# A fused layer-norm, attention and NF4 feed-forward kernel: opening with all tiles requested at once and another order of work

## What was changed

Tiles 8 to 15 are requested right behind tiles 0 to 7, each waiting only for the tile eight before it. In ScalarE's stream the normalisations, evacuations and casts of the opening stand in another order, two casts of one early group coming before the weights' and one behind; tiles 14 and 15 are normalised by VectorE. TensorE transposes tiles 14 and 15 between the two halves of step 0's first products. Unit 2's ramps all stand in steps 0 and 1, unit 3's in steps 2 and 3. The statistics of the second half begin in step 3, and five of the thirteen weight items of step 3 come before its last slot. The store of unit 0's weights comes after unit 1's casts.

```diff
-STAT_AT = {4: range(16, 22), 6: range(22, 27), 7: range(27, 32)}
+STAT_AT = {3: {0: 16, 3: 17}, 4: {0: 18, 1: 19, 2: 20, 3: 21, 4: 22}, 6: {k: 23 + k for k in range(6)}, 7: {1: 29, 2: 30, 3: 31}}
...
-NORM_DVE = [0, 1, 2, 3, 4, 8, 9, 10, 11] + list(range(16, 32))
-NORM_ACT = [5, 6, 7, 12, 13, 14, 15]
+NORM_DVE = [0, 1, 2, 3, 4, 8, 9, 10, 11, 14, 15] + list(range(16, 32))
+NORM_ACT = [5, 6, 7, 12, 13]
...
-RAMP_AT = {0: (1, 3, 16), 1: (2, 0, 8), 2: (2, 8, 16), 3: (3, 0, 16)}
+RAMP_AT = {0: (1, 3, 16), 1: (2, 0, 16), 2: (3, 0, 8), 3: (3, 8, 16)}
...
-W_CUT = {5: [0, 0, 0, 1, 2, 3, 5], 8: [0, 0, 0, 1, 2, 3, 8], 13: [0, 0, 0, 0, 0, 0, 13], 4: [0, 0, 0, 0, 0, 0, 4],
+W_CUT = {5: [0, 0, 0, 1, 2, 3, 5], 8: [0, 0, 0, 1, 2, 3, 8], 13: [0, 0, 2, 3, 5, 5, 13], 4: [0, 0, 0, 0, 0, 0, 4],
...
@@ sync: loads
-            for tt in range(8):
+            for tt in range(16):
+                if tt >= 8:
+                    sp.wait_ge(nat_in[tt - 8], 16)
                 load_nat(tt)
...
             sp.dma_start(dsc[DB - 1:DB, :], scl[1][0:1, :]).then_inc(sc_out, 16)
-            for tt in range(8, 16):
-                load_nat(tt)
...
-                if s == 3:
+                if s == 1:
                     load_stat(16)
                     load_stat(17)
@@ scalar: the opening
-            for n in range(8):
+            for n in range(4):
                 ramp(0, n)
...
-            for n in range(8, 16):
+            for n in range(4, 16):
                 ramp(0, n)
...
-            early_evac(0)
+            early_evac(0, (0,))
+            normal(12)
+            normal(13)
+            early_evac(0, (1,))
             early_highs(0)
             early_evac(1)
-            normal(12)
-            normal(13)
+            early_high(1, 0)
+            early_high(1, 1)
             for o in (0, 4, 5):
                 w_high(0, o)
+            early_high(1, 2)
             for tt in (8, 9):
                 for hh in (0, 1):
                     evac(tt, hh)
-            early_highs(1)
             early_evac(2)
-            normal(14)
-            normal(15)
+            early_high(2, 0)
+            early_high(2, 1)
             for o in (1, 3, 6, 2):
                 w_high(0, o)
+            early_high(2, 2)
...
-            early_highs(2)
             early_evac(3)
-            early_highs(3)
-            for tt in range(12, 16):
+            early_high(3, 0)
+            early_high(3, 1)
+            for tt in (12, 13):
                 for hh in (0, 1):
                     evac(tt, hh)
-
-            store_w(0)
+            early_high(3, 2)
+            for tt in (14, 15):
+                for hh in (0, 1):
+                    evac(tt, hh)
...
+            ramps_of(0, 0, 1)
             p1_copy(0)
-            ramps_of(0, 0, 2)
+            ramps_of(0, 1, 3)
             sil_a(0)
-            ramps_of(0, 2, 4)
+            ramps_of(0, 3, 4)
+            ramps_of(1, 0, 1)
             for o in W_ORDER:
                 w_high(1, o)
+            store_w(0)
             early_highs(5)
             p1_copy(1)
+            ramps_of(1, 1, 2)
             early_highs(6)
+            sil_a(1)
             early_highs(7)
-            sil_a(1)
-            ramps_of(1, 0, 4)
+            ramps_of(1, 2, 4)
...
+                if s == 3:
+                    for o in (0, 4, 5):
+                        w_high(2, o)
                 ramps_of(s, 0, 2)
...
                 if s == 3:
-                    for o in W_ORDER:
+                    for o in (1, 3, 6, 2):
                         w_high(2, o)
@@ vector: the opening
-            early_made(0)
             normal(8)
             normal(9)
-            for i in range(4):
-                w_item(0, i)
+            w_item(0, 0)
+            w_item(0, 1)
+            early_sums(0)
+            w_item(0, 2)
+            w_item(0, 3)
+            for g in range(NG):
+                early_low(0, g)
             early_made(1)
             for i in (4, 5, 6, 7, 9):
                 w_item(0, i)
-            normal(10)
-            normal(11)
+            for tt in (10, 11, 14, 15):
+                normal(tt)
@@ tensor
-                for tt in (6 + 2 * e, 7 + 2 * e) if e < 3 else (12, 13, 14, 15):
+                for tt in (6 + 2 * e, 7 + 2 * e):
                     half_tile(tt, 0)
                     half_tile(tt, 1)
...
-                            along(s)
+                            along(s, (0, 1))
+                            if s == 0:
+                                for tt in (14, 15):
+                                    half_tile(tt, 0)
+                                    half_tile(tt, 1)
+                            along(s, (2, 3))
```

More of the change, by code:

```diff
@@ L514, in load_blocks @@
                 n = x_number(c)
-                for tt in range(tp * 8, tp * 8 + 8):
+                for tt in range(tp * 8, tp * 8 + 8) if n else range(16, 32):
                     sp.wait_ge(xs_out[nat_slot(tt)], 16 * nat_use(tt) + 16)
@@ L630, in _ @@
                     load_scl(NU, 1)
-                if s == 3:
+                if s == 1:
                     load_stat(16)
                     load_stat(17)
-                for tt in STAT_AT.get(s, ()):
+                for tt in STAT_AT.get(s, {}).values():
                     if tt + 2 < 32:
@@ L896, in normal, with early_evac @@
                               scale=y[:, 1, i:i + 1]).then_inc(xn_act, 1)
-            def early_evac(e):
+            def early_evac(e, rows=(0, 1)):
                 if e >= 2:
@@ L902, in early_evac @@
                     act.wait_ge(eb_out[e % 2], 32)
-                for r in (0, 1):
+                for r in rows:
                     act.wait_ge(et_done, 2 * e + r + 1)
@@ L1413, in background @@
                     d_items(*DOWN_AT[s])
-                for tt in list(STAT_AT.get(s, ()))[slot:slot + 1]:
-                    stats(tt)
+                if slot in STAT_AT.get(s, ()):
+                    stats(STAT_AT[s][slot])
                 if s == ROOTS_AT and slot == 1:
@@ L1740, in _, with along @@
             BANK = {"p1": 0, "p2": 0, "p7": 1, "p4": 1, "p5": 2, "p3": 2}
-            def along(s):
+            def along(s, ks):
                 h, u, j = STEPS[s]
-                for k in range(4):
+                for k in ks:
                     for name in FIRST:
```

## What the kernel has to compute

```python
xn = _layernorm(x)                        # x: (4, 1024, 1024)
q = transpose(xn, (2, 0, 1))              # attention over the batch of 4, per column
prob = softmax(einsum('lnc,lmc->lnm', q, q) / 1024 ** 0.5)
s = xn + transpose(einsum('lnm,lmc->lnc', prob, q), (1, 2, 0))
Wg, Wu, Wd = (NF4[codes] * scales)        # (2752, 1024), (2752, 1024), (1024, 2752)
inter = silu(xn @ Wg.T) * (xn @ Wu.T)
g = silu(inter @ Wd.T)
out = x + s * g
```

## Baseline

| | |
|---|---|
| median of three runs | 2580.44 us |
| the profiled execution's own time | 2580.22 us |
| span of the profile | 2578.3 us |
| TensorE busy | 2426.9 us (94%) |
| VectorE busy | 1648.3 us (64%) |
| ScalarE busy | 995.1 us (39%) |
| TensorE idle before the products of line 1681 | 75.1 us |
| one ramp on ScalarE (line 730), mean | 1142 ns |
| TensorE busy from 0 to 100 us | 30.0 us |
| TensorE busy from 300 to 340 us | 39.9 us |

### Its profile

One profiled execution on the slowest core, in us unless ns is written; L12 is line 12 of the kernel. 1 busy time (PEld: TensorE's weight loads), 2 busy tenths in 40 slices (PEclk: granted clock), 3 DMA queues, 4 the chain that ended last, 5 costly groups with the idle time before them and its releaser, 6 DMA issues.

```text
span 2578.3 us, 30323 instructions
## 1 busy us (share of the span) xinstructions
PE 2426.9 (94%) x11214; PEld 1112.4 (43%) x11214; DVE 1648.3 (64%) x2864; ACT 995.1 (39%) x1263; POOL 84.0 (3%) x72
## 2 busy tenths in 40 slices
PE   2579899999998899999999999999999999999999
PEld 1334444444443344444444444444444444444444
DVE  6687877778888866777887887655531431431431
ACT  5777577666676533454444441211000000000001
POOL 0000000000000000000000000000001001011011
PEclk6789999999999999999999999999999999999999
DMA  6646576676666678555655654316877777767764
GB/s 228 200 144 216 188 226 193 198 228 206 202 224 197 221 256 294 200 195 185 212 208 192 216 179 160 130 67 244 345 303 277 283 291 291 294 265 293 315 265 159
DMA packets 171856, 579.52 MB, mean 225 GB/s; under 512 B 17633, under 2 KB 42897, under 8 KB 153917
## 3 DMA queue, kind: packets, MB, share of 16 engines
q1 hardware_dynamic: 136716, 289.21, 33.1%
q10 hardware_dynamic: 34992, 288.37, 29.7%
HBM read 388.76 MB, written 188.75 MB: 224 GB/s over the span
## 4 chain that ended last, share of the span: by engine, by line
PE 73%; DVE 10%; DMA 7%; issue 5%; ACT 3%; SPq 1%; POOL 0%; DVEq 0%; POOLq 0%; ACTq 0%
PE ps L1681 43%; PE ps L1821 30%; DMA isc<-arena 2%; DVE arena L1310 2%; DMA arena<-xnsc 2%; ACT arena L730 1%; DMA arena<-in_x 1%; DVE arena L1189 1%; DVE arena L1214 1%; DVE arena L1303 1%; PE ps L1638 1%; DMA arena<-in_gu 1%; DMA xsc<-arena 1%; ACT arena L915 1%; DVE arena L1480 0%
## 5 line engine op out<-in xcount | busy, mean ns | idle before, releaser
L1681 PE MATMUL ps<-arena 128*128 128x512 f16 x7152 | 1570.9, 382 | 75.1 <-DVE arena L1475 35.0
L1681 PEld LDWEIGHTS ps<-arena 128*128 128x128 f16 x7152 | 701.6, 98 | 931.7 <-issue 50.6
L1821 PE MATMUL ps<-arena 128*128 128x512 f16 x3696 | 797.9, 379 | 0.1
L730 ACT ACTIVATE arena<-arena,bias_t 128x1024 f32<-128x1024 f32 (+1 forms) x520 | 574.5, 1142 | 39.3 <-DMA arena<-in_gu 26.4
L1821 PEld LDWEIGHTS ps<-arena 128*128 128x128 f16 x3696 | 361.3, 98 | 436.6 <-issue 0.5
L1310 DVE TENSOR_TENSOR arena<-arena 128x512 f16<-128x512 f32 x364 | 249.0, 685 | 18.4 <-ACT arena L883 16.6
L1101 ACT ACTIVATE arena<-arena,e_d 128x512 f32<-128x512 f32 x48 | 34.6, 721 | 424.3 <-DVE arena L1603 219.4
L931 ACT ACTIVATE arena<-ps,gate_back 128x512 f32<-128x512 f32 x84 | 57.4, 683 | 361.3 <-PE ps L1681 361.2
L1303 DVE CAST arena<-arena 128x512 f16<-128x512 f32 x336 | 137.3, 421 | 56.5 <-DMA isc<-arena 49.4
L695 POOL TENSOR_TENSOR arena<-arena 128x512 f32<-128x512 f32 x64 | 82.0, 1290 | 2480.9 <-DMA arena<-in_xt 2176.6
L941 ACT ACTIVATE arena<-arena,gate_back 128x512 f32<-128x512 f32 x84 | 60.6, 721 | 253.7 <-DVE arena L1477 233.4
(11 more groups left out here) (110 smaller groups left out, 1098.4 us busy)
## 6 DMA issues: line engine op xcount, KB each, us to landing
isc<-arena SPq DMA_DIRECT2D x308, 256.0 KB, 2.4
arena<-wdsc ACTq DMA_DIRECT2D x28, 2816.0 KB, 10.2
arena<-isc ACTq DMA_DIRECT2D x28, 2816.0 KB, 18.0
arena<-xnsc SPq DMA_DIRECT2D x48, 1024.0 KB, 10.8
wsc<-arena ACTq DMA_DIRECT2D x21, 1792.0 KB, 6.6
arena<-in_x SPq DMA_DIRECT2D x48, 512.0 KB, 5.4
arena<-in_gu ACTq DMA_DIRECT2D x43, 512.0 KB, 4.3
wdsc<-arena SPq DMA_DIRECT2D x77, 256.0 KB, 2.1
```

Source lines behind the costliest of these rows:

```text
L730: a_.activation(buf, src, ACT.Prelu, bias=bias_t[:, i:i + 1], scale=scale, alpha=alpha).then_inc(ramps, 1)
L1681: ins = t_.matmul(ps[:, bank, :], wreg[:, b, w, wa, k, :], xreg[:, j, o, k, xa, :], start=start and (k, wa, xa) == (0, 0, 0), stop=stop an ...
L1821: ins = t_.matmul(ps[:, bank, :], ring_w[b][:, k, wa, g, :], ring_i[b][:, k, xa, :], start=first and (k, wa, xa) == (0, 0, 0), stop=r not ...
```

## On the chip

Run time went down by 1.3%.

The changed kernel took 2546.95 us (median of four executions, 2543.47 to 2553.62 us) against 2580.78 us before: ratio 0.9868 with a 95% interval of 0.9856 to 0.9881, 34 us less. Executed again, together with the experiments, it took 2549.17 us (2548.20 to 2551.29 us), ratio 0.9871 (0.9855 to 0.9887). The forecast was 2563 us (2555 to 2574): the direction held, the size was about half.

What follows compares the result with a forecast made beforehand. The opening was taken as bound by a chain through loads, VectorE and ScalarE. Gains of 10 + 2 + 5 + 1 = 18 us, less 1 us for new waits, gave 2563 us, 2555 to 2574 us in 8 cases of 10.

Steps and rivals of the forecast that it cites:

- the loads: Opening: token tiles 8 to 15 requested with the others, so the statistics end near 30 us; about 10 us less.
- the stretch up to step 1: Store and reload of normalised tiles before unit 1's weights: reordering and a later store gain 2 to 4 us at most.
- the wait before step 4: The 9.2 us before step 4: five of thirteen items moved forward and unit 2's ramps done earlier take 5 us off.
- the statistics: Second half of the tokens: earlier, shorter requests for its statistics may give 1 us.
- new waits: Deduction of 1 us from the summed gain of 18 us, for waits the change might add.
- the forecast's premise: From about 300 us TensorE is nearly always busy, so the opening's gain reaches the end almost whole.
- the way to the other side: Steps 0 and 1: eight more ramps (9 us) on ScalarE delay unit 1's weights; 2587 us; chance of slower 0.06.

## Looking back

### Why the forecast had the direction but half the size

The forecast was 17 us less, from four terms: the loads 10, the stretch up to step 1 another 2, the wait before step 4 another 5, the statistics 1, less 1 for new waits. Measured were 32 to 34 us. The step that failed most is the second: the stretch up to step 1, put at 2 us, gave 10 to 12 us. It was kept small because the last tiles were expected to leave later; they left earlier.

**The main cause.** TensorE reaches the part of the kernel where it is nearly always busy 27.5 to 34 us earlier (its first transposed tile of the second half at 276.5 and 270.0 us in two traces, against 303.9 us), and what follows lasts as long as before, within about 3 us; TensorE is busy there 98% of the time before and after. So the forecast's premise held that what the opening gains arrives at the end. The gain is made of three parts: 9 us from the loads; 10 to 12 us from a shorter chain between the statistics and step 1, by the order of the opening and the later store of unit 0's weights; 8 to 13 us from fewer and shorter waits of TensorE in steps 4 to 6.

**The loads: right.** With all tiles requested at once the transfers ran on at 401 to 421 GB/s and the statistics were complete at 31.5 us instead of 40.6. That part alone, put into the old kernel, took it from 2580.8 to 2571.2 us. The Trainium skill, "DMA: Bandwidth & Descriptors", section "Where 436 GB/s comes from", puts one core's share of HBM, whose bandwidth two cores divide, at about 358 GB/s and says that this side binds for transfers between HBM and SBUF; it also names a measured 425 GB/s. Here, with one core at work, the trace shows up to 421 GB/s, above that share.

**The stretch to step 1: the term that failed most.** It was put at 2 us ("2 to 4 us at most"). From the complete statistics to the start of step 1 the kernel took 88.7 us before and 78.5 us after (77.0 us in the second trace): 10.2 to 11.7 us less. Two things were underrated.

- The order of the opening. The forecast saw the transposes of tiles 14 and 15 move behind half of step 0's products and concluded that these tiles would leave later. They left 16.5 us earlier (82.1 against 98.6 us), 7.4 us beyond the loads' share. In the old order ScalarE first waited 4 us for VectorE's sums, the banks for the transposes came free late, and TensorE idled 9.3 us (to 94.3 us) ahead of step 0, the operands of whose first half were complete at 89.2 us. With the old order alone put back, step 1 started 6.3 us later and the kernel took 2559.6 us instead of 2549.2. Which of the moves within this order counts most isn't separated.
- The store of unit 0's weights. In the old place its 1.8 MB left together with the last normalised tiles. With only this store put back, the chain showed 11.7 us instead of 4.6 for the store of the tiles, step 1 started 5.5 us later, and the kernel took 2557.2 us (in four executions, one of which overlaps with the changed kernel's). The other pair agrees: of two kernels with the old order of the opening, the one with the store in its old place had the reload complete at 105.3 us, the one with the late store at 100.7 us, though the last tile left ScalarE at 89.5 and 89.1 us. The store is issued from ScalarE's queue, the tiles from SyncE's. By the Trainium skill, "DMA: Bandwidth & Descriptors", section "Issuing engines are not separate DMA queues", transfers of either share the same 16 engines and interleave; the trace agrees with this, by those 11.7 us.

Together the two shift step 1 by 11.8 us when undone one at a time; 10.2 and 11.7 us are there in the two traces.

**ScalarE's ramps ahead of unit 1's weights: no cost.** The forecast charged the four ramps (activations that turn codes into values) of unit 2 that come first. They ended before VectorE had the weights ready: ScalarE then idled 3.5 us for VectorE. With the ramps in their old places step 1 started at the same 110.0 us. So the way to the other side that the forecast feared most, the extra ramps holding up unit 1's weights, didn't come.

**The wait before step 4: wrong place.** Five of 9.2 us were to vanish. The wait stayed (8.1 and 9.1 us); TensorE only does two more products ahead of it. From the start of step 1 to the end of that wait the kernel takes 62.0 us before and 67.2 us after, which is 61.9 us without the 5.3 us of those 24 matmuls: nothing was gained there. VectorE's two waits for unit 2's ramps (4.8 us, the first two lines here, from before) are gone. In their place it waits 3.9 us for ScalarE's activation of line 942 (the third line, from after). In ScalarE's stream eight ramps stand ahead of this activation in both kernels, unit 2's before and unit 3's after, and it ends 45.2 and 45.8 us behind the start of step 1:

```profile
169.34 1.22 DVE L1189 TENSOR_TENSOR arena<-arena 128x1024 f32<-128x1024 f32 x1 [1.46 <-ACT arena L730]
173.93 1.22 DVE L1189 TENSOR_TENSOR arena<-arena 128x1024 f32<-128x1024 f32 x1 [3.36 <-ACT arena L730]
```

```profile
155.80 0.75 DVE L1454 SCALAR_TENSOR_TENSOR arena<-arena,up_back 128x512 f32<-128x512 f32 x1 [3.87 <-ACT arena L942]
```

From its end VectorE works without a wait until TensorE's wait is over at 177.2 us, and two tiles' statistics (2.4 us) now stand among its work.

**Steps 4 to 6: underrated.** One microsecond was forecast from the statistics, and none from anything else between the wait before step 4 and the first transposed tile of the second half. That the 5 and 1 us together come near the 8 to 13 measured between step 1 and that tile is luck, as the 5 us came from another place. From the end of the wait before step 4 to the first transposed tile the old kernel takes 112.7 us, 107.4 us without the same two products; the changed one 99.3 and 94.7 us. The idle time of TensorE there falls from 10.4 us (3.0, 0.7 and 6.7) to 3.4 or 1.0 us, and what the lower granted clock costs behind a wait comes on top: 168 matmuls behind the step 6 wait took 38.8 us before, and 36.4 us where that wait was only 0.5 us. With the old places of the statistics and of unit 2's items put back the kernel took 2556.9 us, 7.7 us more; with the old places of the ramps 2551.6 us (2546.2 to 2559.5), within the scatter. From the start of step 1 to the first transposed tile the traces show 174.6 us before, 168.8 us with the old statistics and items, 169.5 us with the old ramps, and 166.5 and 161.6 us after. So neither change alone makes the gain; how it divides among statistics, items and ramps isn't settled.

**Step by step undone, the parts sum to more than the whole**: 9.6, 10.4, 8.0, 7.7 and 2.4 us make 38 us, against 32 us by the median of all executions. That a later TensorE finds more of VectorE's work ready would explain it, but no run isolates this, and the scatter of up to 13 us between the executions of one kernel may be enough.

### What to carry to other kernels

Follow the chain through each in-order stream, and ask of every instruction in it whose wait it makes others inherit: here TensorE held step 0's products, half of them ready to run, behind transposes that waited for ScalarE, which waited for VectorE. A bulk store that nobody waits for still has a price when a short store and reload on the critical path leaves at the same moment: here 5.5 us at step 1. Moving items forward doesn't shorten the wait for the last of them when another wait takes the place of the one removed: before step 4 unit 2's ramps were out of the way, but unit 3's stood in the same place in ScalarE's stream.

### What the runs showed of the hardware

In one pair of executions of the same kernel a small wait cost nearly double. Behind 3.44 us of idle TensorE, 168 matmuls took 39.25 us at a mean granted clock of 0.92: it read 0.50 (1.2 GHz) for the first 5 us behind the wait, and 1.00 (2.4 GHz) from 243.5 us. Behind 0.49 us of idle the same matmuls took 36.43 us at 1.00. This cost doesn't grow with the wait: behind waits of 4.2 to 6.7 us in the same place, in five other kernels, they took 37.9 to 38.8 us.

When transfers land decides part of this. One tile's load held VectorE up for 4.26 us in the first of these executions and for 2.33 us in the second, and a reload landed 1.6 us earlier in the second; TensorE reached its first transposed tile of the second half 6.5 us apart. In all, eight executions of this kernel took 2543.5 to 2553.6 us; the shortest of them were not traced, so what made them short stays open.
